# Blur, max pools and patch products on eight cores: halves in natural column order, one blur matrix, 8 by 8 patches

## The chip, the cores and the metric

The kernel runs on the 8 cores of one Trainium2 chip, the same program on each with other data, and no core talks to another. The time is that of the slowest core, in device microseconds (us). The engines of a core are named as in the profile: PE (TensorE, matrix products; PEld is its loading of weights), DVE (VectorE), ACT (ScalarE), POOL (GpSimd) and SP (SyncE, which here only issues DMAs). A name with a q, such as SPq, is the sequencer of that engine. SBUF is the memory on the core, PSUM the 8 banks that PE writes.

## The reference

The input x has 2 images of 256 channels of 128 x 128 pixels, float32. `_gn` subtracts the mean of a group of 8 channels and divides by its standard deviation.

```python
x = x + blur(_gn(x))        # each channel: 4 x 4 taps [1,3,3,1] x [1,3,3,1] / 64, columns and rows wrap around
y = _gn(x)
gap = mean(y, over the pixels)                        # one number a channel, 256 an image
s = relu(relu(gap @ w1.T + b1) @ w2.T + b2)           # one score a channel
q = clip(floor(s), 0, 5)
pool(k) = max over a k x k window of y, k = 1, 3, 5, 7, 9, 11, 13, no wrap
x = x + (s - q) * pool(q + 1) + (q + 1 - s) * pool(q) + y
```

So each channel needs the max pools of two neighbouring radii, and which two is known only when the scores are there. The scores need the mean and variance of all 256 channels of the image after the blur.

## The kernel before, in words

**Who does what.** A core owns 64 channels of one image. Its tensors have 128 partitions: partitions 0 to 63 hold the left 64 columns of the channels, 64 to 127 the right 64, transposed, so that a column of 128 pixels lies contiguous. The right half is mirrored: its column 0 is the image's last one. So in both halves buffer index 1 is the image's outer edge, index 0 a border of -1e38, and index 65 (`COLS + 1`) the first column of the other half.

**Loads.** SP issues all loads in a written order (`FIRST_LOADS`, `BLUR_LOADS`, `THEN_LOADS`): the own channels (`xt`, tensor `own`, 4 pieces), the blur matrix, then the blur's input (`xc`, tensor `shared`, 5 pieces) mixed with the first regions of other channels. Later regions are loaded by ACT (L568), six at most in flight or in use (`TILES`).

**Blur (L451 to L471).** 17 banks of 4 columns. A bank takes 5 tiles of 26 rows; the stationary operand is a tile of input pixels (116 pixels x 64 channels), the moving one the blur matrix. Left and right half have different matrices because of the mirror, so each product is done twice, at 64 columns of the array each. DVE scales a finished bank and adds it to `own` (`add_blur`, L682).

**Patch products (L473 to L486).** The statistics of the 192 channels of the image that other cores own are not got by blurring them. For each of 24 groups of 8 channels, a region of 35 x 38 pixels in each of 128 partitions, PE multiplies patches of 4 x 8 pixels (32 stationary columns) with their 7 x 14 neighbourhoods (98 moving ones), 32 patches a group, four side by side in the array. ACT packs the patches (L577) and takes the result (L583). `WOVEN` says after which blur banks a group's products stand in PE's program, the other groups follow the blur. At the end `weighted` comes from 98 products (L525, one for each place of the neighbourhood), on which the scores wait. An fp32 product is two records in the trace, and each has a weight load beside it.

**Max pools (L693 to L727, L830 to L840).** DVE makes radius 1 from `own` in 6 chunks of columns (`CUTS`), each along the columns (two `max` operations) and along the rows (two more). Radius r is made from radius r - 1 with one operation each way. Chunks go in the order 0 to 5; the along-columns step of the next chunk stands ahead of the along-rows step of the present one. Two buffers take turns, `pool_odd` and `pool_even` (which lies over `shared`). The last chunk needs the other half's column, which an exchange brings (L346, two DMAs by SP, issued when a radius is complete). Each radius from 1 to 5 is stored to a table in HBM (L359), all by SP and in program order; `TABLES_FIRST` says how many chunks are stored ahead of the exchange.

**Scores and end.** The steps of `work_out_score` stand between the chunks of radius 5, from its fourth chunk on (`SCORE_AFTER`). They end with the addresses (L813, L814) and four diagonal matrices (L828). Then POOL gathers the two chosen radii from the tables (L446, 8 gathers: four pieces of 16 columns, the larger radius and the smaller), in order. It first waits until every chunk of piece 0 is in the table, of all five radii. PE sums own values, the two gathers and radius 6 with the diagonals into PSUM (L541, in `OUT_ORDER`), for 40 columns; DVE does the other 24 (L869, L874); SP stores (L368).

## Time and profile before

| | us |
|---|---|
| median of 3 runs | 221.47 (220.33 to 221.78) |
| the profiled execution | 220.46 |
| its span, core 4, the slowest | 218.6 |
| spans of the other cores | 211.9 to 217.2 |
| PE busy | 126.4 (58%), 2492 products |
| DVE busy | 171.7 (79%) |
| ACT, POOL busy | 59.5, 38.5 |
| the chain that ended last | DVE 30%, PE 29%, DMA 20%, "issue" 13% |

Read it in stages: up to about 58 us loads and blur, up to 92 us radius 1, up to 174 us radii 2 to 5 with the scores, then the weighted sum and the stores. A wait "issue" is one for which the profile shows nothing that the engine waited for.

### The profile page before, as it was taken

The page shows a single profiled execution, that of the slowest core. Times are in us where ns is not written, and L with a number is a line of the kernel's source. Part 1 is how long each engine was busy: PE and PEld are TensorE (multiplying, and loading weights), DVE is VectorE, ACT ScalarE, POOL GpSimd, SP SyncE. Part 2 cuts the span into 40 slices and gives each one's busy share as a digit, 9 for nine tenths or more (in the row PEclk, how much of TensorE's full clock was granted, in tenths as well). Part 3 has the DMA queues.
Part 4 walks back from the last instruction along what each step waited for, and adds up shares of the span by engine and source line. Part 5 has one row for each costly group of instructions (what it writes and reads, how often), then busy time and mean ns, then how long its engine had stood idle before and what let it go on. Part 6 is the DMA issues. An engine that isn't in the chain of part 4 may idle for free.

```text
span 218.6 us, 5618 instructions; the slowest of 8 cores (211.9 to 218.6 us)
## 1 busy us (share of the span) xinstructions
PE 126.4 (58%) x2492; PEld 98.7 (45%) x2492; DVE 171.7 (79%) x183; ACT 59.5 (27%) x122; POOL 38.5 (18%) x88
## 2 busy tenths in 40 slices
PE   0000497939778889692653864541020199999980
PEld 0000496929768778581653854430020144444430
DVE  0456629952499999999999959999999999992460
ACT  2000002211454778963052370000001230013520
POOL 6778830000000000000000000000000287430000
PEclk9999999785999999978578596555555559999996
DMA  5999999999962566789999999999999379999996
GB/s 133 313 310 282 274 243 238 215 225 263 338 202 72 189 184 198 259 250 310 307 295 266 374 375 347 330 322 346 347 342 366 130 204 316 363 314 286 364 385 276
DMA packets 13160, 60.97 MB, mean 279 GB/s; under 512 B 2200, under 2 KB 3084, under 8 KB 9716
## 3 DMA queue, kind: packets, MB, share of 16 engines
q1 hardware_dynamic: 9392, 39.97, 58.2%
q10 hardware_dynamic: 2592, 12.26, 18.6%
q0 software_dynamic: 1152, 8.39, 12.3%
q8 instruction: 19, 0.31, 0.6%
q14 instruction: 5, 0.04, 0.1%
HBM read 35.12 MB, written 25.17 MB: 276 GB/s over the span
## 4 chain that ended last, share of the span: by engine, by line
DVE 30%; PE 29%; DMA 20%; issue 13%; SPq 4%; ACT 0%; DVEq 0%
DMA shared<-in_own_c 13%; PE conv_ps L541 11%; DVE along L706 10%; PE conv_ps L469 9%; DMA shared<-shared 8%; DVE pool_odd L721 7%; DVE shared L721 6%; PE pair_ps L483 3%; PE pair_ps L541 3%; DVE along L709 2%; PE shift_ps L541 2%; PE small_ps L541 2%; DVE own L682 1%; DVE pool_odd L724 1%; SPq L320 1%
## 5 line engine op out<-in xcount | busy, mean ns | idle before, releaser
L483 PE MATMUL pair_ps<-ring 128*32 128x98 f32 x1536 | 47.4, 288 | 21.2 <-issue 21.2
L483 PEld LDWEIGHTS pair_ps<-ring 128*32 128x32 f32 x1536 | 42.8, 130 | 24.2 <-issue 23.4
L446 POOL DMA_INDIRECT ring<-pool_tables,addr x8 | 15.1, 1883 | 151.8 <-DVE addr L814 143.7
L469 PE MATMUL conv_ps<-blur_mat,shared 116*64 116x78 f32 (+4 forms) x660 | 34.2, 267 | 9.1 <-issue 7.6
L469 PEld LDWEIGHTS conv_ps<-blur_mat,shared 116*64 116x64 f32 x660 | 31.9, 157 | 11.2 <-issue 10.6
L577 ACT ACTIVATE ring<-ring,neg_shift 128x1024 f32<-128x1024 f32 x24 | 28.5, 1189 | 29.2 <-DMA ring<-in_groups_x 28.8
L721 DVE TENSOR_TENSOR pool_odd<-along 128x1024 f32<-128x1024 f32 (+3 forms) x18 | 28.3, 1576 | 0.2
L706 DVE TENSOR_TENSOR along<-pool_odd 128x1024 f32<-128x1024 f32 (+3 forms) x18 | 28.1, 1576 | 0.1
L721 DVE TENSOR_TENSOR shared<-along 128x1024 f32<-128x1024 f32 (+3 forms) x18 | 28.1, 1574 | 0.0
L682 DVE SCALAR_TENSOR_TENSOR own<-conv_ps,own_r,own 128x512 f32<-128x512 f32 (+1 forms) x17 | 12.0, 723 | 14.2 <-PE conv_ps L469 14.2
L706 DVE TENSOR_TENSOR along<-shared 128x1024 f32<-128x1024 f32 (+3 forms) x12 | 18.7, 1573 | 2.4 <-DMA shared<-shared 2.4
L663 DVE BATCH_NORM_STATS2 bn<-own 128x6 f32<-128x512 f32 x16 | 9.9, 680 | 8.2 <-DMA own<-in_own_t 8.2
L874 DVE SCALAR_TENSOR_TENSOR own<-ring,col,own 128x1024 f32<-128x1024 f32 x6 | 7.4, 1283 | 8.5 <-DMA ring<-pool_tables,addr 8.5
L491 PE MATMUL small_ps<-own_mv,cst 128*128 128x1 f32 x2 | 0.6, 348 | 23.2 <-DVE own_mv L665 23.2
L590 ACT ACTIVATE shift_ps<-own,own_neg 128x512 f32<-128x512 f32 x16 | 11.1, 692 | 1.9 <-issue 1.0
L583 ACT COPY pairs<-pair_ps 128x98 f32<-128x98 f32 x24 | 5.5, 231 | 20.5 <-PE pair_ps L483 20.5
L632 ACT ACTIVATE own<-conv_ps,own_add 128x512 f32<-128x512 f32 x6 | 4.1, 687 | 25.3 <-PE conv_ps L541 25.3
L541 PE MATMUL conv_ps<-own,diag 128*128 128x512 f32 x12 | 8.5, 870 | 4.3 <-DVE diag L828 4.3
L491 PEld LDWEIGHTS small_ps<-own_mv,cst 128*128 128x128 f32 x2 | 0.5, 310 | 23.1 <-issue 23.1
L541 PE MATMUL conv_ps<-ring,diag 128*128 128x512 f32 x24 | 10.6, 592 | 0.0
L709 DVE TENSOR_TENSOR along<-along,own 128x1024 f32<-128x1024 f32 (+3 forms) x6 | 9.5, 1581 | 0.2
L724 DVE TENSOR_TENSOR pool_odd<-pool_odd,along 128x1024 f32<-128x1024 f32 (+3 forms) x6 | 9.5, 1580 | 0.2
(141 smaller groups left out, 121.6 us busy)
## 6 DMA issues: line engine op xcount, KB each, us to landing
ring<-in_groups_x ACTq DMA_DIRECT2D x18, 665.0 KB, 6.8
pool_tables<-pool_odd SPq DMA_DIRECT2D x6, 1024.0 KB, 16.3
pool_tables<-shared SPq DMA_DIRECT2D x4, 1024.0 KB, 20.7
ring<-in_groups_x SPq DMA_DIRECT2D x6, 665.0 KB, 34.7
shared<-in_own_c SPq DMA_DIRECT2D x3, 1120.0 KB
own<-in_own_t SPq DMA_DIRECT2D x3, 1024.0 KB, 9.9
pool_tables<-pool_odd SPq DMA_DIRECT2D x6, 512.0 KB, 13.1
pool_tables<-pool_odd SPq DMA_DIRECT2D x3, 768.0 KB, 18.9
```

Of the source, the lines that this page charges most:

```text
L446: pool.indirect_dma_start(gather_slot(n, i), None, tables[n].rearrange("r p w (h a) -> (r p w h) a", a=1), bass.IndirectOffsetOnAxis(addr[ ...
L469: mm = nc.tensor.matmul(dst[mine, first:outs, a:b], blur_in[:, n + ahead, r, mine], mat, start=(ahead == 0), stop=(ahead == 1 or outs == 1))
L483: mm = nc.tensor.matmul(dst[mine], packed[g % PACKS][:, n * PATCH:(n + 1) * PATCH], region[g % TILES][:, r:r + NR, c:c + NC], start=(turn ...
L541: return nc.tensor.matmul(out_ps[bank_no % len(out_ps)][:], diag[:, term, :], src, start=start, stop=stop)
L577: nc.scalar.activation(dst, src, ACT.Identity, bias=neg_shift[:, g:g + 1], accum_out=chan_sums[:, g:g + 1]).then_inc(pack_done, 1)
L590: nc.scalar.activation(squares, own[:, 1 + n * SQ:1 + (n + 1) * SQ], ACT.Square, bias=own_neg[:], accum_out=own_sq[:, n:n + 1]).then_inc(s ...
L663: ins = nc.vector.bn_stats(bn[:, n], flat[:, n * BN:(n + 1) * BN])
L682: stt(mine, conv_ps[n % CONV_RING][:, 0:(b - a) * H].rearrange("p (w h) -> p w h", h=H), own_r[:], mine, ALU.mult, ALU.add).then_inc(blurr ...
L706: k = stepped(tt(dst, src[:, a:b], src[:, a + 2:b + 2], ALU.max))
L709: k = stepped(tt(dst, dst, src[:, a + 1:b + 1], ALU.max))
L721: ins = tt(dst, src[:, :, 0:H], src[:, :, 2:H + 2], ALU.max)
L724: ins = tt(dst, dst, src[:, :, 1:H + 1], ALU.max)
```

## The change

Both halves now keep the image's column order. The left half's partner column is at index 65, the right half's at index 0, and the -1e38 borders are at the opposite ends. One blur matrix serves all 128 partitions. The blur covers 66 columns instead of 65 and takes 18 input tiles instead of 17 (of the last only one column). The exchange fills index 65 of one half and index 0 of the other, so chunk 0 and chunk 5 both need it: a table `ORDER` gives the order of the chunks by radius, with chunk 0 last in radii 2 to 5 and third in radius 6. Chunks are cut at 4, 16, 32, 48, 60 instead of 8, 16, 32, 48, 60. Patches are 8 x 8 (64 stationary columns, 11 x 14 = 154 moving, 16 a group). Radius 1 takes three operations at half length each way instead of two at full length. `xc2` to `xc4` are each loaded ahead of a region; five region buffers instead of six.

```diff
-BLUR_COLS = HALF + 1
+BLUR_COLS = HALF + 2
-XT_CUTS = [0, 16, 32, 48, 65]
+XT_CUTS = [0, 17, 33, 49, 61, 66]
-CUTS = [0, 8, 16, 32, 48, 60]
+CUTS = [0, 4, 16, 32, 48, 60]
+ORDER = {1: [0, 1, 2, 3, 4, 5], 2: [1, 2, 3, 4, 5, 0], 3: [1, 2, 3, 4, 5, 0], 4: [1, 2, 3, 4, 5, 0], 5: [1, 2, 3, 4, 5, 0], 6: [1, 2, 0, 3, 4, 5]}
-PR, PC = 4, 8
+PR, PC = 8, 8
-TILES = 6
+TILES = 5
-WOVEN = {5: 1, 7: 1, 9: 1, 11: 1, 12: 1, 13: 1, 14: 1, 15: 1, 16: 1}
+WOVEN = {4: 1, 6: 1, 8: 1, 10: 1, 12: 1, 14: 1, 15: 1, 16: 1}
-THEN_LOADS = ["region0", "xc2", "region1", "xc3", "region2", "xc4", "region3", "region4", "region5"]
+THEN_LOADS = ["xc2", "region0", "xc3", "region1", "xc4", "region2", "region3", "region4"]
-TABLES_FIRST = {1: 0, 2: 0, 3: 0, 4: 4, 5: 4}
+TABLES_FIRST = {1: 0, 2: 0, 3: 0, 4: 5, 5: 5}
...
             def exchange(buf):
-                for half in range(2):
-                    mine, other = slice(half * OWN, (half + 1) * OWN), slice((1 - half) * OWN, (2 - half) * OWN)
-                    sp.dma_start(buf[mine, COLS + 1], buf[other, COLS]).then_inc(neighbour_in, 16)
+                sp.dma_start(buf[0:OWN, COLS + 1], buf[OWN:P, 1]).then_inc(neighbour_in, 16)
+                sp.dma_start(buf[OWN:P, 0], buf[0:OWN, COLS]).then_inc(neighbour_in, 16)
...
-                for c in range(CHUNKS):
+                for place, c in enumerate(ORDER[radius]):
                     a, b = cut(c)
-                    if c == TABLES_FIRST[radius]:
+                    if place == TABLES_FIRST[radius]:
...
-                        for half in range(2):
-                            mine = slice(half * OWN, (half + 1) * OWN)
-                            mats = blur_mat[:, half].rearrange("p (o q) -> p o q", q=OROWS)
-                            mat = mats[:, TCOL:TCOL + outs - 1, 0:b - a] if ahead else mats[:, 0:outs, 0:b - a]
-                            mm = nc.tensor.matmul(dst[mine, first:outs, a:b], blur_in[:, n + ahead, r, mine], mat,
-                                                  start=(ahead == 0), stop=(ahead == 1 or outs == 1))
+                        tile = n + ahead
+
+                        filled = IROWS if tile + 1 == TILE_COLS else TPIX
+                        mats = blur_mat[0:filled].rearrange("p (o q) -> p o q", q=OROWS)
+                        mat = mats[:, TCOL:TCOL + outs - 1, 0:b - a] if ahead else mats[:, 0:outs, 0:b - a]
+                        mm = nc.tensor.matmul(dst[:, first:outs, a:b], blur_in[0:filled, tile, r], mat,
+                                              start=(ahead == 0), stop=(ahead == 1))
...
-                if c == CHUNKS - 1 and radius > 1:
+                if c in (0, CHUNKS - 1) and radius > 1:
                     dve.wait_ge(neighbour_in, 32 * (radius - 1))
-                k = stepped(tt(dst, src[:, a:b], src[:, a + 2:b + 2], ALU.max))
                 if radius == 1:
-                    dve.wait_ge(step, k)
-                    k = stepped(tt(dst, dst, src[:, a + 1:b + 1], ALU.max))
+
+                    even, odd = dst[:, 0:b - a:2], dst[:, 1:b - a:2]
+                    dve.wait_ge(step, stepped(tt(odd, src[:, a + 1:b:2], src[:, a + 2:b + 1:2], ALU.max)))
+                    dve.wait_ge(step, stepped(tt(even, src[:, a:b - 1:2], odd, ALU.max)))
+                    k = stepped(tt(odd, odd, src[:, a + 3:b + 2:2], ALU.max))
...
-                ins = tt(dst, src[:, :, 0:H], src[:, :, 2:H + 2], ALU.max)
                 if radius == 1:
-                    dve.wait_ge(step, stepped(ins))
-                    ins = tt(dst, dst, src[:, :, 1:H + 1], ALU.max)
-
+                    even, odd = dst[:, :, 0:H:2], dst[:, :, 1:H:2]
+                    dve.wait_ge(step, stepped(tt(odd, src[:, :, 1:H:2], src[:, :, 2:H + 1:2], ALU.max)))
+                    dve.wait_ge(step, stepped(tt(even, src[:, :, 0:H - 1:2], odd, ALU.max)))
+                    ins = tt(odd, odd, src[:, :, 3:H + 2:2], ALU.max)
+                else:
+                    ins = tt(dst, src[:, :, 0:H], src[:, :, 2:H + 2], ALU.max)
...
```

What stands where is shown at three places. First PE, around the products of the first woven group (`pair_ps<-ring`) amid the blur (`conv_ps<-blur_mat,shared`). Before:

```order
L469 MATMUL conv_ps<-blur_mat,shared 64x4x26 x2
L469 MATMUL conv_ps<-blur_mat,shared 64x3x26 x2
L469 MATMUL conv_ps<-blur_mat,shared 64x4x24 x2
L469 MATMUL conv_ps<-blur_mat,shared 64x3x24 x2
L483 MATMUL pair_ps<-ring 32x98 [waits pack_done]
L483 MATMUL pair_ps<-ring 32x98 x31
L469 MATMUL conv_ps<-blur_mat,shared 64x4x26 [waits blurred]
```

Now, one bank of the blur earlier:

```order
L480 MATMUL conv_ps<-blur_mat,shared 128x4x24
L480 MATMUL conv_ps<-blur_mat,shared 128x3x24
L494 MATMUL pair_ps<-ring 64x154 [waits pack_done]
L494 MATMUL pair_ps<-ring 64x154 x15
L480 MATMUL conv_ps<-blur_mat,shared 128x4x26 [waits xc_in2,blurred]
L480 MATMUL conv_ps<-blur_mat,shared 128x3x26
```

A blur bank has 10 products instead of 20, a group 16 instead of 32, and the first group stands ahead of the blur's sixth bank. PE's products in all: 1246 before (2492 records), 758 after.

Second, SP from the stores of radius 4 (`pool_tables<-shared`) through radius 5 (`pool_tables<-pool_odd`). Before:

```order
L359 DMA pool_tables<-shared 128x1024 [waits pool_chunk] x2
L359 DMA pool_tables<-shared 128x2048 [waits pool_chunk] x2
L346 DMA shared<-shared 64x128 [waits pool_chunk]
L346 DMA shared<-shared 64x128
L359 DMA pool_tables<-shared 128x1536
L359 DMA pool_tables<-shared 128x512
L359 DMA pool_tables<-pool_odd 128x1024 [waits pool_chunk] x2
L359 DMA pool_tables<-pool_odd 128x2048 [waits pool_chunk] x2
L346 DMA pool_odd<-pool_odd 64x128 [waits pool_chunk]
L346 DMA pool_odd<-pool_odd 64x128
L359 DMA pool_tables<-pool_odd 128x1536
L359 DMA pool_tables<-pool_odd 128x512
```

Now:

```order
L370 DMA pool_tables<-shared 128x1536 [waits pool_chunk]
L370 DMA pool_tables<-shared 128x2048 [waits pool_chunk] x2
L370 DMA pool_tables<-shared 128x1536 [waits pool_chunk]
L370 DMA pool_tables<-shared 128x512 [waits pool_chunk]
L356 DMA shared<-shared 64x128 [waits pool_chunk]
L357 DMA shared<-shared 64x128
L370 DMA pool_tables<-shared 128x512
...
L370 DMA pool_tables<-pool_odd 128x512 [waits pool_chunk]
L356 DMA pool_odd<-pool_odd 64x128 [waits pool_chunk]
L357 DMA pool_odd<-pool_odd 64x128
L370 DMA pool_tables<-pool_odd 128x512
```

Ahead of the exchange of radii 4 and 5 stand five stores of 60 columns instead of four of 48, and the one behind it is that of chunk 0.

Third, DVE behind the score's diagonals: the end of radius 5 (`pool_odd<-along`) and the start of radius 6. Before:

```order
L721 TENSOR_TENSOR pool_odd<-along 128x512 [waits table_out0_5,step]
L706 TENSOR_TENSOR along<-pool_odd 128x8x128 [waits pool_chunk] x2
L721 TENSOR_TENSOR shared<-along 128x1024 [waits table_out1_0,step]
L706 TENSOR_TENSOR along<-pool_odd 128x16x128 [waits pool_chunk]
L721 TENSOR_TENSOR shared<-along 128x1024 [waits table_out1_1,step]
L706 TENSOR_TENSOR along<-pool_odd 128x16x128 [waits pool_chunk]
```

Now:

```order
L848 TENSOR_SCALAR diag<-cst,col 128x128 x3
L744 TENSOR_TENSOR pool_odd<-along 128x512 [waits table_out0_0,step]
L726 TENSOR_TENSOR along<-pool_odd 128x12x128 [waits pool_chunk]
L726 TENSOR_TENSOR along<-pool_odd 128x16x128 [waits pool_chunk]
L744 TENSOR_TENSOR shared<-along 128x1536 [waits table_out1_1,step]
L726 TENSOR_TENSOR along<-pool_odd 128x4x128 [waits neighbour_in,pool_chunk]
```

The chunk that radius 5 finishes last, behind the diagonals, is chunk 0 instead of chunk 5; radius 6 takes up an exchanged column in its third step along the columns instead of its sixth.

## Rows read from the trace of the kernel before

**Rows 1.** Page, DMA queues: packets, MB, share of 16 engines.

```profile
q8 instruction: 19, 0.31, 0.6%
```

**Rows 2.** Timeline of DVE: start, us, line, operation, tiles, count, idle before.

```profile
19.91 2.47 DVE L663 BATCH_NORM_STATS2 bn<-own 128x6 f32<-128x512 f32 x4 [1.65 <-DMA own<-in_own_t]
...
29.38 0.75 DVE L682 SCALAR_TENSOR_TENSOR own<-conv_ps,own_r,own 128x512 f32<-128x512 f32 x1 [2.34 <-PE conv_ps L469]
...
40.85 1.23 DVE L706 TENSOR_TENSOR along<-own 128x1024 f32<-128x1024 f32 x1
...
57.58 0.75 DVE L682 SCALAR_TENSOR_TENSOR own<-conv_ps,own_r,own 128x512 f32<-128x512 f32 x1 [4.94 <-PE conv_ps L469]
58.37 2.29 DVE L706 TENSOR_TENSOR along<-own 128x2048 f32<-128x2048 f32 x1
...
90.17 0.69 DVE L709 TENSOR_TENSOR along<-along,own 128x512 f32<-128x512 f32 x1
...
92.29 0.17 DVE L743 MEMSET shared<- 128x128 f32 x1
```

**Rows 3.** Timeline of PE, blur and woven products.

```profile
36.49 4.96 PE L469 MATMUL conv_ps<-blur_mat,shared 116*64 116x104 f32 x80 [1.45 <-DMA shared<-in_own_c]
...
48.35 3.50 PE L469 MATMUL conv_ps<-blur_mat,shared 116*64 116x72 f32 x44 [3.81 <-issue]
...
68.01 1.77 PE L469 MATMUL conv_ps<-blur_mat,shared 116*64 116x104 f32 x40
69.72 1.58 PE L483 MATMUL pair_ps<-ring 128*32 128x98 f32 x64
```

**Rows 4.** Weight loads by form, 58 to 70 us, then 184 to 205 us: count, busy us, mean ns, idle.

```profile
L469 PEld LDWEIGHTS conv_ps<-blur_mat,shared 116*64 116x64 f32 x145 | 6.0, 136 | 2.0 <-issue 1.8
L483 PEld LDWEIGHTS pair_ps<-ring 128*32 128x32 f32 x145 | 3.3, 108 | 1.0 <-issue 0.8
...
L541 PEld LDWEIGHTS conv_ps<-ring,diag 128*128 128x128 f32 x16 | 3.0, 190 | 3.8 <-issue 3.8
```

**Rows 5.** Timeline of PE after the blur.

```profile
105.49 4.52 PE L483 MATMUL pair_ps<-ring 128*32 128x98 f32 x127 [5.98 <-issue]
...
142.27 2.21 PE L525 MATMUL pair_ps<-pair_w,pairs 128*32 128x3 f32 x128 [2.85 <-issue]
149.29 0.56 PE L525 MATMUL pair_ps<-pair_w,pairs 128*32 128x3 f32 x23 [4.81 <-issue]
```

**Rows 6.** Timeline of DVE, radii 3 to 5.

```profile
128.00 0.69 DVE L706 TENSOR_TENSOR along<-shared 128x512 f32<-128x512 f32 x1 [2.42 <-DMA shared<-shared]
...
167.32 0.68 DVE L706 TENSOR_TENSOR along<-shared 128x512 f32<-128x512 f32 x1
...
174.42 0.69 DVE L721 TENSOR_TENSOR pool_odd<-along 128x512 f32<-128x512 f32 x1
```

**Rows 7.** The exchange behind radius 4, then that behind radius 1.

```profile
L346 SPq DMA_DIRECT2D shared<-shared x2: 467/540/612, 150.1 to 150.6; - x2
...
DMA to landing us min/median/max: 9.8/12.4/14.9
...
DMA to landing us min/median/max: 3.4/4.5/5.7
```

**Rows 8.** Busy time by window: PE, PEld, DVE, ACT, POOL, PEclk, DMA share, GB/s.

```profile
128.00:150.00 22.00, 10.52 (x393) 9.70 (x381) 21.83 (x23) 2.68 (x8) 0.00 (x0) 0.61 1.02 338
165.50:175.00 9.50, 1.04 (x3) 0.94 (x4) 9.04 (x37) 1.74 (x2) 1.44 (x2) 0.50 0.56 228
```

**Rows 9.** Timelines of SP, POOL and PE at the start of the weighted sum.

```profile
176.59 1.25 SPq L359 DMA_DIRECT2D pool_tables<-pool_odd  x2
...
173.26 1.16 POOL L446 DMA_INDIRECT ring<-pool_tables,addr  x1 [143.67 <-DVE addr L814]
...
184.50 7.03 PE L541 MATMUL conv_ps<-ring,diag 128*128 128x512 f32 x16
```

**Rows 10.** The first gather: DMA from issue to landing.

```profile
DMA to landing us min/median/max: 8.1/8.1/8.1
```

94 lines of the change are left out of this document (53 added, 41 removed).

## The prediction

> **What bounds the kernel now.** I first read the spans, then the chain of waits, then the timelines of the engines on it, each for what ended the idle time. DVE is the thread. It idles for the blur up to 57.6 us, the longest time 4.94 us [rows 2]. From there it works almost without a gap through radius 1 (done at 92.3 us) and radii 2 to 5. The one gap on the way is the exchange behind radius 2, for which it idles 2.42 us up to 128.0 us [rows 6]. At 174.5 us the diagonals are ready and PE starts the weighted sum, which it does without a gap, own values first, gathered ones from 184.5 us [rows 9].
>
> Two things lie just beside that thread. DMA is saturated (share 1.02, 338 GB/s) through radius 4 and lets go only after 165.5 us [rows 8]. And PE pauses for something that the profile calls issue: 3.81 us amid the blur [rows 3], 5.98 us amid the patch products, 2.85 and 4.81 us amid the last ones [rows 5]. Between pauses lie 127 or 128 products, each with a weight load, so 256 instructions, and a queue that carries instructions moved 19 packets of 16 KB [rows 1]. I take the pauses for instruction loading: a stretch of 128 short products lasts 2.21 us and the next begins 7.0 us after it began.
>
> The Trainium skill, "Runtime: NRT & Kernel Launch", section "Instruction fetch mechanics", says that instructions come in blocks of 256 and that the fetch is hidden behind the rate of issue. By that rule fewer PE instructions would save nothing, and the sum below would lose the 3.81 us that I count in the head, giving about 229 us. The size of the block agrees with the trace; that it is hidden does not.
>
> **The head, to the end of radius 1.** The last piece of the own channels is 5 columns instead of 17, so one statistics operation instead of four (2.47 us) stands behind its landing [rows 2]; with one column more to load, PE starts about 1.5 us earlier. A full-clock blur bank takes 1.70 us now (68.01 to 69.72) and a group 1.58 us [rows 3].
>
> A new bank is 20 records that use the whole array. Streaming 512 columns takes 0.43 us a record (6.87 us for 16) [rows 9], 0.84 ns a column, so the bank's 20 records of 91 columns on average need 1.5 us. The weight loads of 32, 64 and 128 columns are 108, 136 and 190 ns long [rows 4]: 0.85 ns a column above a fixed part, 109 ns for 128 columns, more than the 76 ns of columns. Today a tile's load (54 ns) and columns (76 ns) would add up to 130 ns, but a bank takes 1.70 us for 20 such pairs, 85 ns. So loads hide under products and the longer of the two counts. The new bank then takes 20 x 109 ns = 2.2 us; between 1.5 us (loads cost nothing) and 3.7 us (nothing hides). I take 2.2. A new group: 32 records of 154 columns, two at a time, 2.07 us, with today's overhead 2.2.
>
> Four banks end about 35.5 us, since the first runs at a low clock and load-bound. Then banks 5 to 9 take 11.0 us, two groups 4.4 us. Region 1 now stands behind `xc3`, which I let cost 2 us of waiting. The ninth bank is ready at 52.9 us instead of 57.6: that is the 3.81 us pause, gone because the 340 records ahead of it now reach past the eleventh bank, and the earlier start, less the slower banks. Eight more banks and five groups take 28.6 us and a wait for region 2 about 1.3 us: the last bank is there at 82.8 us, the sixteenth at 78.4 us.
>
> DVE: an operation at half length of a 16-column chunk costs what 1024 elements cost, 1.23 us, and six of them 7.5 us against four of 2.29 us and their gaps, 9.3 us [rows 2]. Chunk 4 comes to 5.9 us, chunk 5 to 2.7 us (from 0.69 and 1.23 us). So DVE no longer sets this stage, PE does. Behind bank 16: 78.4 + 0.8 + 5.9 + 0.4 + 2.7 = 88.2, against 92.3: **-4.1 us**. Ends: -8 us with banks of 1.5 us, +3 us if PE's clock falls in the waits.
>
> No row shows operations with a stride of two elements. Below they cost as contiguous ones; above as if the skipped elements were read, 2.29 instead of 1.23 us, three half operations a chunk, about +9 us behind PE's waits. I take the lower end, as only the innermost step changes. The Trainium skill, "SBUF — State Buffer", says of its 16-byte lines that two hits a line keep full rate, which two floats at this stride give.
>
> **Radii 2 to 5.** Same columns, same operations, but the exchanged column is needed earlier. In radius 3 it is needed after 100 column steps instead of 108, each 0.143 us (2.29 us for 16 columns) [rows 2]: 1.1 us more on the 2.42 us wait, if the stores of radius 1 ahead of it move with DVE: **+1.2 us** (0 to +6; more regions are still to be loaded then).
>
> In radius 5 the margin is now 167.3 less 165.5 (issued 150.6, landed 14.9 later): 1.8 us [rows 6, 7]. It is needed 14.5 us behind radius 4 (100 column steps and the first score step) instead of 17.3 (167.3 less 150.0): -2.8. Ahead of it in SP's queue stand 12 columns more, 0.79 MB at 338 GB/s: -2.3 [rows 8]. A wait of **+3.3 us** results (0 to +7), directly in the score's path. Shorter covers between score steps and each radius starting behind its predecessor's last chunk: **+0.4 us**.
>
> Diagonals ready: 174.5 - 4.1 + 1.2 + 3.3 + 0.4 = 175.3 us.
>
> **The gathers.** This is the largest term. POOL's first gather starts at 173.26 us, 1.2 us ahead of the diagonals' end [rows 9]. It waits for all radii of chunks 0 and 1 in the table. Radius 5's chunk 0 is now made behind the diagonals, where chunk 5 was (174.4 us) [rows 6]. SP first issues two exchange DMAs, then this store: issued at 177.2 us in today's times [rows 9]. It lands 3.4 us later at best (an exchange on a half-idle queue) and up to 14.9 later [rows 7]; DMA is at 0.56 there [rows 8], so I take 3.4: 180.6 us. The first gather starts 7.3 us later. It takes 8.1 us to land [rows 10], so it landed at 181.4 with 3.1 us to spare: PE stalls **+4.2 us** between own and gathered values (+2.5 to +9). The cover gone is PE's own terms, 10 us; what is late next is the second and third gather, in step with the first. Radius 6's exchanged column is late too, but DVE waits for gathers at the end anyway: nothing. Not counted: the stores in front of the gathers get out of their way.
>
> **The sum** against the profiled execution, 220.5 us (1.9 us more than its span): 220.5 - 4.1 + 1.2 + 3.3 + 0.4 + 4.2 = **225.5 us**. That execution is 1.0 us under the median shown, 221.5 us. About 1% is what a measurement can tell.
>
> **Rivals.**
> - *Faster.* Banks take 1.5 us, both exchanges land in time, the gather's delay costs its least: -8 + 0.4 + 2.5 = -5.1, 215.4 us. For it: PE's pauses were long, and DVE's work is really less by 25% in radius 1. Against it: DMA is full from radius 2 on, so a faster DVE only finds its exchange late. 0.20.
> - *No change.* The head gains its 4, exchanges move with DVE, the gather costs 4: 220.8 us. 0.18.
> - *Patch products late.* 16 groups are left at 85 us; at half clock a group takes 4.3 us, to 154 us, then 308 short records with two pauses of 4.8 us, 15 us: `weighted` at 169 us. DVE wants it near 160 us. It decides when a group takes over 3.8 us. In place of the 3.3: +8, 230 us. For it: two groups take 4.52 us in places, and a new group has half as many columns again to stream [rows 5]. Against it: a block of instructions holds four groups now, and half clock all along is unlikely. 0.12.
> - *Stride.* Operations at stride two at the upper price: 234 us. 0.05.
> - Forecast: 0.45.
>
> Faster takes the first rival but for its edge: 0.19. Within 1% (218.3 to 222.7): the second and the forecast's lower edge: 0.20. Slower: 0.61. The range of 8 in 10 leaves out the stride and half of the fast case: 217 to 230.5. Since cases of both signs count, the forecast's own range is 222.5 to 229.
>
> **What would show it.** Right: no issue pause before the ninth bank; PE's records of a bank 2.2 us apart at full clock; DVE waits for PE in radius 1, which ends near 88 us; a wait of 3 to 4 us for the exchange in both radius 3 and radius 5; a gap of about 4 us on PE behind its own terms, released by a gather. Wrong: a bank at 1.5 us, no wait in radius 5, or a first gather that lands before PE has done its own terms; a `weighted` on which DVE waits.

## The result: 14% slower, where 2% was forecast

The changed kernel takes 250.76 us in the median of ten runs (249.28 to 255.63), the kernel before 219.93 us beside it (218.27 to 221.78): 1.139 times as long, with a 95% interval of 1.134 to 1.144. In some executions the cores of one half of the chip run some per cent slower; ratios leave these out, and where too few others are left for a ratio, medians of all are told. The forecast was 225.5 us, its range 217 to 230.5. Slower was right; the size was not.

The profiled execution spans 246.4 us on core 0, against 218.6 us before. Its 27.8 us more lie in three stages: radius 1 ends 3.8 us later (96.1 against 92.3 us, where 88.2 was forecast); from there to the diagonals it takes 17.3 us more (done 195.6 against 174.5 us); and the rest takes 6.7 us more (50.8 against 44.1 us).

**The head.** PE's timeline of the changed kernel (start and length in us, line, tiles, shapes, count, idle time before it):

```profile
23.88 17.32 PE L480 MATMUL conv_ps<-blur_mat,shared 116*128 116x104 f32 x80
41.38 4.52 PE L480 MATMUL conv_ps<-blur_mat,shared 116*128 116x104 f32 x20
45.83 3.27 PE L494 MATMUL pair_ps<-ring 128*64 128x154 f32 x32
49.03 4.68 PE L480 MATMUL conv_ps<-blur_mat,shared 116*128 116x104 f32 x40
53.65 2.35 PE L494 MATMUL pair_ps<-ring 128*64 128x154 f32 x32
91.61 10.39 PE L494 MATMUL pair_ps<-ring 128*64 128x154 f32 x128
```

A bank is 20 records. From the first patch group on, two banks take 4.68 us, 117 ns a record, and a group 2.35 us; 2.2 us each were forecast. But the first four banks take 17.32 us, 4.33 us each and 217 ns a record, and the fifth 4.52 us: nearly twice as long for the same records. The kernel before took 8.53 us for its first four banks, and only the first of them was slow (about 3 us, the third 1.55):

```profile
25.96 8.53 PE L469 MATMUL conv_ps<-blur_mat,shared 116*64 116x104 f32 x160
```

Lengths nearly twice as long would fit the lower of PE's two clock levels, 1.2 and 2.4 GHz. The windows do not show it: their columns are as in [rows 8] (PEclk third from the end), and the granted clock stands at 1.00, the upper level, in both kinds of stretch.

```profile
24.00:41.00 17.00, 17.00 (x82) 17.00 (x81) 6.76 (x14) 0.26 (x1) 6.83 (x7) 1.00 1.02 229
49.00:53.60 4.60, 4.60 (x42) 4.54 (x40) 4.21 (x5) 0.00 (x0) 0.00 (x0) 1.00 0.99 297
61.00:98.00 37.00, 37.00 (x390) 34.89 (x388) 30.63 (x37) 17.66 (x41) 0.00 (x0) 0.95 0.33 105
```

So what makes the five banks slow stays open. DMA is as busy in the fast stretch (0.99) as in the slow one (1.02).

The last of these lines shows a second thing. From 61 to 98 us PE is busy all the time, and DMA moves 105 GB/s at a share of 0.33: it has little to load, as the region buffers come free only when PE has used them. Before, the same stretch had PE at 30.4 us and DMA at 190 GB/s. The loads that are missing there come later, on top of the stores.

**The radii.** DVE's timeline of the changed kernel, its waits and the end of the score:

```profile
96.12 0.17 DVE L762 MEMSET shared<- 64x128 f32 x1
130.23 0.69 DVE L726 TENSOR_TENSOR along<-shared 128x512 f32<-128x512 f32 x1 [1.75 <-DMA shared<-shared]
148.65 2.29 DVE L744 TENSOR_TENSOR shared<-along 128x2048 f32<-128x2048 f32 x1 [1.41 <-DMA pool_tables<-shared]
155.10 0.69 DVE L726 TENSOR_TENSOR along<-pool_odd 128x512 f32<-128x512 f32 x1 [4.15 <-DMA pool_odd<-pool_odd]
184.86 0.69 DVE L726 TENSOR_TENSOR along<-shared 128x512 f32<-128x512 f32 x1 [11.52 <-DMA shared<-shared]
194.74 0.88 DVE L848 TENSOR_SCALAR diag<-cst,col 128x128 f32<-128x128 f32 x4
```

Before, the one wait of this kind was 2.42 us [rows 6]. Now DVE waits 1.75, 4.15 and 11.52 us for exchanged columns (radii 3, 4 and 5) and 1.41 us for a store, 18.8 us in all: 16.4 of the 17.3 us. SP's queue shows why (start, time in it, line, tiles, count):

```profile
135.58 13.22 SPq L370 DMA_DIRECT2D pool_tables<-pool_odd  x6
148.85 10.16 SPq L370 DMA_DIRECT2D pool_tables<-shared  x5
159.29 1.74 SPq L356 DMA_DIRECT2D shared<-shared  x1
197.39 0.59 SPq L370 DMA_DIRECT2D pool_tables<-pool_odd  x1
```

SP spends 13.2 us on radius 3's six stores, up to 5.2 us on one, though their chunks are all there: the queue takes no more. Before, these six took 5.5 us. The five of radius 4 are issued as their chunks come, at 0.3 to 0.6 us each. The exchange behind radius 4 is issued in time, at 159.3 us, but its column lands only at 184.8. Before, its second half was issued at 150.6 us and landed 14.9 us later [rows 7]; now that takes 23.7 us, and 19.5 to 24.5 us on the eight cores. The last region is packed at 151.9 us instead of 129.8, so until then region loads and stores share the engines.

**The end.** Radius 5's chunk 0 is stored at 197.39 us, behind the diagonals, and POOL's first gather starts at 201.36. PE pauses for it:

```profile
208.72 8.69 PE L552 MATMUL conv_ps<-ring,diag 128*128 128x512 f32 x16 [2.17 <-DMA ring<-pool_tables,addr]
```

It is 2.17 us on core 0 and 1.67 to 3.43 us on the eight cores, where 4.2 us was forecast. The same sixteen products took 7.03 us before [rows 9]. From 206 to 243 us core 0's granted clock is 0.81, and it was 0.97 from 184 to 217 us before. The products of the weighted sum take 7.1 us more in all on this core, and what follows the last of them is 2.7 us shorter; with the pause that makes up this stage.

### The profile page after: what moved, and what is told of

The parts are those of the page before. It is cut to its first block, busy times and chain, and to the rows that moved or that the text cites. A ratio compares the mean times of both kernels' runs of the same rounds, so it can differ in the third digit from the quotient of the medians.

```text
span 246.4 us, 3689 instructions; the slowest of 8 cores (233.4 to 246.4 us)
## 1 busy us (share of the span) xinstructions
PE 172.9 (70%) x1516; PEld 139.4 (57%) x1516; DVE 166.3 (67%) x198; ACT 60.8 (25%) x122; POOL 38.4 (16%) x87
## 4 chain that ended last, share of the span: by engine, by line
PE 41%; DMA 32%; DVE 18%; issue 5%; SPq 2%; ACT 0%; DVEq 0%; POOLq 0%
PE conv_ps L480 19%; DMA shared<-shared 15%; PE conv_ps L552 9%; DMA pool_odd<-pool_odd 7%; PE pair_ps L494 6%; DMA own<-in_own_t 6%; DVE along L726 5%; DMA ring<-pool_tables,addr 3%; PE pair_ps L552 3%; DVE shared L744 2%; DVE bn L674 2%; DVE pool_odd L744 2%; SPq L356 1%; PE small_ps L552 1%; PE shift_ps L552 1%
## 5 line engine op out<-in xcount | busy, mean ns | idle before, releaser
L494 PE MATMUL pair_ps<-ring 128*64 128x154 f32 x768 | 68.9, 347 | 13.0 <-ACT ring L594 13.0
L494 PEld LDWEIGHTS pair_ps<-ring 128*64 128x64 f32 x768 | 63.0, 163 | 16.6 <-ACT ring L588 15.4
L480 PE MATMUL conv_ps<-blur_mat,shared 116*128 116x104 f32 (+6 forms) x340 | 51.4, 320 | 0.0
L480 PEld LDWEIGHTS conv_ps<-blur_mat,shared 116*128 116x128 f32 (+1 forms) x340 | 49.8, 234 | 2.2 <-issue 1.3
L726 DVE TENSOR_TENSOR along<-pool_odd 128x1536 f32<-128x1536 f32 (+2 forms) x18 | 28.1, 1575 | 4.1 <-DMA pool_odd<-pool_odd 4.0
L744 DVE TENSOR_TENSOR shared<-along 128x1536 f32<-128x1536 f32 (+2 forms) x18 | 28.1, 1572 | 0.0
L726 DVE TENSOR_TENSOR along<-shared 128x1536 f32<-128x1536 f32 (+2 forms) x12 | 18.7, 1576 | 12.1 <-DMA shared<-shared 12.1
L744 DVE TENSOR_TENSOR pool_odd<-along 128x1536 f32<-128x1536 f32 (+2 forms) x12 | 18.8, 1573 | 0.0
L594 ACT COPY ring<-pair_ps 128x154 f32<-128x154 f32 x24 | 6.6, 276 | 27.0 <-PE pair_ps L494 27.0
L552 PEld LDWEIGHTS conv_ps<-ring,diag 128*128 128x128 f32 x24 | 5.7, 241 | 11.6 <-issue 7.5
```

What stands on the lines that cost most here:

```text
L480: mm = nc.tensor.matmul(dst[:, first:outs, a:b], blur_in[0:filled, tile, r], mat, start=(ahead == 0), stop=(ahead == 1))
L494: mm = nc.tensor.matmul(dst[mine], packed[g % PACKS][:, n * PATCH:(n + 1) * PATCH], region[g % TILES][:, r:r + NR, c:c + NC], start=(turn ...
L552: return nc.tensor.matmul(out_ps[bank_no % len(out_ps)][:], diag[:, term, :], src, start=start, stop=stop)
L594: nc.scalar.copy(pairs[:, g], pair_ps[g % 2][:, 0:NEAR]).then_inc(pairs_out, 1)
L726: k = stepped(tt(dst, src[:, a:b], src[:, a + 2:b + 2], ALU.max))
L744: ins = tt(dst, src[:, :, 0:H], src[:, :, 2:H + 2], ALU.max)
```

## The theories and the experiments

**Theory 1**: the blur with 128 columns to load a record, and the slow pace at which PE begins it, is the main cause. **Theory 2**: the patches of 8 by 8 with one region buffer less. **Theory 3**: the order of the chunks, with the exchange behind five stores and chunk 0 last. **Theory 4**: DMA as a whole is the limit, so that what one wait gives up another takes. A fifth came up on the way: a **lock** between DVE and POOL.

They ran in five groups, each on one chip with runs of the kernel before between, whose medians were 223.8 us (narrow blur, small patches, exchange on POOL, pairs alone), 222.6 (the next three and the large patches alone), 225.1 (order, order with pairs, exchange first, pairs with the exchange on POOL), 223.0 (first hold, all three parts) and 223.6 us (second hold). Ratios and differences are to the kernel before in the same group.

### The changed kernel with narrow blur products

```diff
-  mm = nc.tensor.matmul(dst[:, first:outs, a:b], blur_in[0:filled, tile, r], mat,
-                        start=(ahead == 0), stop=(ahead == 1))
+  for half in range(2):
+      mine = slice(half * OWN, (half + 1) * OWN)
+      mm = nc.tensor.matmul(dst[mine, first:outs, a:b], blur_in[0:filled, tile, r, mine], mat,
+                            start=(ahead == 0), stop=(ahead == 1))
```

> The changed kernel, with only the blur's products halved in width again: each of the 340 wide records (weights of 128 columns) becomes two of 64 columns, left and right half side by side in the array, with the one blur matrix for both. Theory 1 (the wide weight load costs the time): in the changed kernel the first four banks take 17.3 us instead of 8.5, since a record is bound by its weight load and PE stays at its low clock level until the first patch products; here they take about 8.5 us, full-clock banks 1.7 us instead of 2.34, radius 1 ends 8 to 12 us earlier and the time falls by 10 us or more, to 240 us or less. Theory 2 (the 8 x 8 patches and the late regions cost it): the head gets shorter, but the exchange waits grow by nearly as much, time 246 to 250 us. Theory 3 (the exchange behind the stores costs it): as theory 2, 246 to 251 us.

238.7 us (234.7 to 242.8), 12 us below the changed kernel's 250.8, though on another chip; by the medians 1.067 of the kernel before, against 1.139. PE's timeline has the banks of before again, 40 records each:

```profile
23.86 3.24 PE L482 MATMUL conv_ps<-blur_mat,shared 116*64 116x104 f32 x40
27.40 4.85 PE L482 MATMUL conv_ps<-blur_mat,shared 116*64 116x104 f32 x120 [0.30 <-DMA shared<-in_own_c]
```

Only the first bank is slow, three take 4.85 us. Radius 1 ends at 89.2 us, 6.9 us earlier than in the changed kernel, and the diagonals are ready at 186.8 us, 8.8 us earlier. The last region is packed 7 us earlier, at 144.7 us, and still the waits for exchanges stay: 3.75, 4.25 and 9.01 us, 17.0 us together against 17.4.

```profile
176.05 0.69 DVE L728 TENSOR_TENSOR along<-shared 128x512 f32<-128x512 f32 x1 [9.01 <-DMA shared<-shared]
```

Theory 1 holds for the head and for some 12 us; it does not carry the rest. And the late regions of a slow PE are at most a small part of what makes DVE wait for exchanges.

### The changed kernel with small patches

```diff
-PR, PC = 8, 8
+PR, PC = 4, 8
```

> The changed kernel, with only the patches back at 4 x 8 pixels (32 products of 32 stationary and 98 moving columns a group instead of 16 of 64 and 154). Theory 1: the wide blur stays, so the first four banks still take 17.3 us; a group takes 1.5 us instead of 2.3, time falls by 3 to 6 us, to 245 us. Theory 2: regions are freed sooner, the DMA backlog behind radius 1 is smaller, the exchange waits (18.8 us in the changed kernel) fall to half, time 236 to 241 us. Against both: PE has 2300 records again, so pauses for instructions come back and may eat all of it, 248 to 252 us.

1.094 (1.087 to 1.102) times the kernel before, 243.2 us. The first four banks still take 17.32 us and the waits for exchanges and for a store are 18.8 us together, as in the changed kernel; radius 1 ends at 94.3 us. PE's pauses for issue are back with the larger number of products (2.3 to 6.0 us). So the patches cost something there, at most 4% (the profiled executions, 244.2 and 248.4 us, say 1.7%), and not by the waits.

### The changed kernel with the exchange on POOL's queue

```diff
-  exchange(pool_buf[buf])          # SP, behind the wait for the radius
+  pool.wait_ge(pool_chunk, radius * CHUNKS)
+  pool.dma_start(buf[0:OWN, COLS + 1], buf[OWN:P, 1]).then_inc(neighbour_in, 16)
+  pool.dma_start(buf[OWN:P, 0], buf[0:OWN, COLS]).then_inc(neighbour_in, 16)
```

> The changed kernel, with only the exchange of columns moved from SP's queue, where it lies behind the table stores, to POOL's own queue. Theory 3 (order in the queue): exchanges land in 2 to 6 us, the waits of 1.8, 4.2 and 11.5 us in radii 3, 4 and 5 go, and the time falls by 12 us or more, to 238 us or less. Theory 4 (DMA as a whole is the limit, the exchange only shows it): DVE runs ahead, then waits for table stores before it can overwrite a buffer (1.4 us of such waits in the changed kernel), and the gathers wait for the stores; the time falls by 6 us at most.

1.102 (1.084 to 1.119), 247.6 us, span 246.6. No wait for an exchange above 0.6 us is left and the diagonals are ready at 186.2 us, 9.4 us earlier. But the first gather starts at 199.5 us, only 1.9 us earlier; PE pauses 10.47 us for it, and DVE waits for gathers instead:

```profile
222.07 1.32 DVE L896 SCALAR_TENSOR_TENSOR own<-ring,col,own 128x1024 f32<-128x1024 f32 x1 [12.85 <-DMA ring<-pool_tables,addr]
```

The spans (246.6 and 246.4 us) show no gain, the ratios (1.102 against 1.139) one of 3%. So most of the wait that was removed has moved to the gathers, as theory 4 has it; that none of it arrives is not shown.

### The kernel before with radius 1 by shared pairs

```diff
-  k = stepped(tt(dst, src[:, a:b], src[:, a + 2:b + 2], ALU.max))   # radius 1: then the middle column
+  tt(odd, src[:, a + 1:b:2], src[:, a + 2:b + 1:2], ALU.max)
+  tt(even, src[:, a:b - 1:2], odd, ALU.max)
+  tt(odd, odd, src[:, a + 3:b + 2:2], ALU.max)
```

> The kernel before, with only radius 1 made by shared pairs: three operations at half length each way instead of two at full length. All theories: DVE saves up to 2 us a 16-column chunk, about 7 us in radius 1; half operations at stride two cost what contiguous ones of the same count cost (1.23 us for 1024 elements). If DVE is the thread, radius 1 ends 3 to 6 us earlier, of which the exchange behind radius 2 takes back 1 to 3 us: time 2 to 4 us lower, 216 to 218 us. If DMA is the limit from radius 2 on, no change, 219 to 221 us.

221.9 us (218.5 to 227.2) beside 223.8: no difference that can be told. Radius 1 ends at 91.1 us, 1.2 us earlier, and the wait for the exchange grows from 2.4 to 3.15 us.

### The kernel before with wide blur products

```diff
-  for half in range(2):
-      mine = slice(half * OWN, (half + 1) * OWN)
-      mats = blur_mat[:, half].rearrange("p (o q) -> p o q", q=OROWS)
-      mm = nc.tensor.matmul(dst[mine, first:outs, a:b], blur_in[:, n + ahead, r, mine], mat,
+  mats = blur_mat[:, 0].rearrange("p (o q) -> p o q", q=OROWS)
+  mm = nc.tensor.matmul(dst[:, first:outs, a:b], blur_in[:, n + ahead, r], mat,
                         start=(ahead == 0), stop=(ahead == 1 or outs == 1))
```

The inputs' taps are symmetric, so one matrix serves the mirrored half too.

> The kernel before, with only the blur's products made 128 columns wide: one product of all 128 channels instead of two of 64, with the one matrix (the taps are symmetric, so the matrices of both halves hold the same numbers). Theory 1 (the wide weight load): the first four banks take 17 us at 4.3 us each instead of 8.5, a bank at full clock 2.34 instead of 1.70; radius 1 ends 6 to 10 us later and the regions follow; time 9 to 15 us over before. Rival (the fewer instructions pay): the pause of 3.8 us amid the blur goes and makes up for it; within 3 us of before.

1.040 (1.029 to 1.050), 231.7 us. PE's timeline:

```profile
24.93 17.32 PE L467 MATMUL conv_ps<-blur_mat,shared 116*128 116x104 f32 x80
42.42 8.79 PE L467 MATMUL conv_ps<-blur_mat,shared 116*128 116x104 f32 x40
53.91 5.32 PE L467 MATMUL conv_ps<-blur_mat,shared 116*128 116x104 f32 x40
60.68 4.69 PE L467 MATMUL conv_ps<-blur_mat,shared 116*128 116x104 f32 x40
```

Here two more banks run before the first patch group (at 51.1 us), and they are slow too; the next two are nearly there, then 2.34 us a bank. POOL does nothing from 42.5 to 51 us, so it does not make them slow. Radius 1 ends at 98.2 us, 5.9 us later than before, and the diagonals are ready at 180.9 us, 6.4 us later: the loss goes straight through, and the one wait for an exchange is 2.91 us. The slow stretch ends with the first patch group in every kernel with a wide blur. By itself the wide blur costs 4%.

### The kernel before with the loads of the blur ahead of the regions

```diff
-THEN_LOADS = ["region0", "xc2", "region1", "xc3", "region2", "xc4", "region3", "region4", "region5"]
+THEN_LOADS = ["xc2", "region0", "xc3", "region1", "xc4", "region2", "region3", "region4", "region5"]
```

> The kernel before, with only the order of the loads changed: xc2, xc3 and xc4 each ahead of a region. PE gets xc2 about 2.8 us earlier, but the regions 1 and 2 later by 4 us; the products of the first groups stand in PE's program amid the blur, so banks 8 and up come later: within 2 us of before by both theories; over 3 us slower if the patch products' place in the program carries the loss.

226.6 us (222.2 to 227.3) beside 222.6; the profiled execution spans 220.3 us against 218.6. Radius 1 ends at 94.1 us and the wait for the exchange is 1.76 us. The fastest execution, 222.2 us, is level with the kernel before: nothing, or up to 2%.

### The changed kernel without wide blur, large patches and fewer buffers

```diff
-TILES = 5
+TILES = 6
```

with `region5` in the loads again, patches of 4 by 8 and blur products of 64 columns as above.

> The changed kernel with three of its parts undone: blur products of 64 columns, patches of 4 x 8, six region buffers. What is left of the change is the natural column order with its chunk order and exchanges, radius 1 by shared pairs, the order of the loads and the order of the patch groups in the blur. Theories 1 and 2 together: PE and the regions are as before, time within 4 us of before plus 3 to 5 us for the late first gather, 224 to 229 us on the scale of before at 221. Theory 3 (chunk order and exchanges carry most of it): over 232 us.

1.070 (1.060 to 1.081), 237.1 us. Radius 1 ends at 88.4 us, 3.9 us earlier than before, and the last region load is issued at 119.8 us against 117.4 before; and still DVE waits 6.61 us (radius 3) and 8.67 us (radius 5) for the exchange, and PE 5.28 us for the first gather. Half of the loss is in the order of the chunks, in the columns' layout or in what else is left of the change. Against 238.7 us with narrow blur alone, small patches and a sixth buffer bring next to nothing.

### The kernel before with the change's order of chunks

```diff
-CUTS = [0, 8, 16, 32, 48, 60]
+CUTS = [0, 4, 16, 32, 48, 60]
+ORDER = {1: [0, 1, 2, 3, 4, 5], 2: [1, 2, 3, 4, 5, 0], 3: [1, 2, 3, 4, 5, 0],
+         4: [1, 2, 3, 4, 5, 0], 5: [1, 2, 3, 4, 5, 0], 6: [1, 2, 0, 3, 4, 5]}
-TABLES_FIRST = {1: 0, 2: 0, 3: 0, 4: 4, 5: 4}
+TABLES_FIRST = {1: 0, 2: 0, 3: 0, 4: 5, 5: 5}
```

> The kernel before with the change's order of chunks alone: cuts at 0, 4, 16, ...; radii 2 to 5 take chunk 0 last, radius 6 third; the exchange behind radius 4 and 5 is issued after five stores. Columns stay mirrored, so only the last chunk needs an exchanged column, and blur, patches, buffers and loads are those of before. Theory 3 (order and exchange carry what the other parts do not, 15 us): DVE waits over 4 us for the exchange in radius 5 and the weighted sum pauses 2 to 5 us at the first gather, since radius 5's chunk 0 is stored last: 5 to 7% slower than before, 232 to 238 us. Rival (the order costs only the late gather, the rest is the natural columns or chance): no wait over 3 us for an exchange, about 1.5% slower, 224 to 227 us.

1.055 (1.037 to 1.072), 235.1 us. Nothing else is changed, and both waits of the forecast are there, on DVE:

```profile
129.33 0.69 DVE L708 TENSOR_TENSOR along<-shared 128x512 f32<-128x512 f32 x1 [3.81 <-DMA shared<-shared]
173.13 0.69 DVE L708 TENSOR_TENSOR along<-shared 128x512 f32<-128x512 f32 x1 [6.45 <-DMA shared<-shared]
183.01 0.87 DVE L830 TENSOR_SCALAR diag<-cst,col 128x128 f32<-128x128 f32 x4
```

and the pause at the first gather, on PE:

```profile
197.44 8.83 PE L546 MATMUL conv_ps<-ring,diag 128*128 128x512 f32 x16 [4.29 <-DMA ring<-pool_tables,addr]
```

The gather's pause is 4.29 us on this core, the slowest, and 2.2 to 4.3 us on the eight (4.2 forecast); the wait in radius 5 is 6.45 us (3.3 forecast), the diagonals are ready at 183.9 us, 9.4 us late. The exchange behind radius 4 takes 19.9 us to land (the longest of its two halves), where 14.9 us was carried over from the kernel before:

```profile
DMA to landing us min/median/max: 16.6/18.2/19.9
```

It takes 17.9 to 20.7 us on the seven cores for which the trace has it, 8.8 to 14.9 us before. Late regions are not the reason everywhere: on core 4 the last region is packed at 127.3 us, earlier than the 129.8 us of before, and the exchange takes 20.4 us. While DMA is as busy as before, it moves less; core 4 from 134 to 150 us, before and now:

```profile
134.00:150.00 16.00, 8.09 (x278) 7.50 (x278) 16.00 (x12) 0.48 (x2) 0.00 (x0) 0.50 1.02 331
134.00:150.00 16.00, 5.27 (x222) 4.69 (x214) 15.97 (x12) 0.24 (x1) 0.00 (x0) 0.61 1.03 301
```

On the eight cores it is 331 to 350 GB/s before and 295 to 317 now. Why the same bytes take longer in this order stays open. Theory 3 is shown for 5.5%.

### The same with radius 1 by shared pairs

Both edits above, in the kernel before.

> The kernel before with the change's order of chunks and radius 1 by shared pairs. Theory 3 with DMA as the limit (theory 4): what radius 1 by pairs gives in the head (about 1.5 us) is given back as a longer wait for the exchange, so the time is that of the order alone within 1%. Rival: the gain of the head stays, 1 to 2 us below the order alone.

1.043 (1.029 to 1.057), 232.4 us. Radius 1 ends at 90.7 instead of 93.4 us; the two waits grow to 5.31 and 7.14 us, from 10.26 to 12.45 us together, and the diagonals are ready at 183.4 instead of 183.9 us. Of 2.7 us gained in the head 0.5 arrive. The times' intervals overlap, so they do not decide; the two traces speak for theory 4.

### The exchange behind radius 4 ahead of its stores

```diff
-TABLES_FIRST = {1: 0, 2: 0, 3: 0, 4: 5, 5: 5}
+TABLES_FIRST = {1: 0, 2: 0, 3: 0, 4: 0, 5: 5}
```

in the changed kernel with narrow blur, small patches and six buffers.

> The changed kernel with blur products 64 columns wide, patches of 4 by 8 and six region buffers (237.1 us, waits of 6.6 and 8.7 us for the exchange), and the exchange behind radius 4 issued ahead of that radius' stores instead of after five of them. Theory 3 in its form that the five stores ahead in the queue make the wait in radius 5: that wait falls by 4 us or more, to under 4.5 us; stores of radius 4 land later but none is waited for before radius 6; 232 to 234 us. Theory 4 (DMA moves what it moves, whatever the order): the wait falls in radius 5, but the pause for the first gather grows by as much, or the wait in radius 5 stays over 6 us: 236 to 239 us.

1.063 (1.050 to 1.077), 237.5 us, against 237.1 with the five stores first. The exchange's second half lands 5.2 to 10.4 us after its issue on the eight cores, and the wait in radius 5 is gone altogether, from 8.67 us; the diagonals are ready at 178.9 instead of 184.7 us. But PE's pause for the first gather is 6.18 us instead of 5.28, DVE waits 6.81 us for gathers, and the time is the same.

```profile
194.96 10.22 PE L554 MATMUL conv_ps<-ring,diag 128*128 128x512 f32 x16 [6.18 <-DMA ring<-pool_tables,addr]
```

Theory 3 is right on what makes the wait, theory 4 on what it is worth there.

### Radius 1 by pairs and the exchange on POOL's queue, in the kernel before

The edit to radius 1 and that to the exchange, as above.

> A version that might beat both: the kernel before with radius 1 by shared pairs and the exchange of the middle columns issued from POOL's queue, where no store stands in front of it. If the exchange waits only behind its queue: DVE's waits for it (2.4 us before, 3.15 us with radius 1 by pairs) are gone, diagonals ready at 171 us or earlier, 217 to 219 us against about 221. If DMA is the limit (theory 4): the stores or gathers come later in exchange and the time is 220 to 222 us.

235.2 us (231.9 to 237.3) beside 225.1: 4 to 5% slower, when the diagonals are ready at 170.0 us, 4.5 us earlier than before, and no exchange is waited for. POOL's timeline of core 0 has the cause:

```profile
170.90 1.02 POOL L434 DMA_DIRECT2D pool_odd<-pool_odd  x2 [24.00 <-DVE pool_odd L731]
172.23 17.16 POOL L447 DMA_INDIRECT ring<-pool_tables,addr  x1 [0.31 <-issue]
189.70 1.01 POOL L447 DMA_INDIRECT ring<-pool_tables,addr  x1 [0.30 <-issue]
```

The first gather is one instruction of 17.16 us, on all eight cores, where it took 1.16 us before; DMA moves nothing in two of the forty slices meanwhile. DVE's maxima of radius 6 run back to back from 170.5 us, and what follows them starts so:

```profile
188.60 3.68 DVE L875 SCALAR_TENSOR_TENSOR own<-shared,col,own 128x1024 f32<-128x1024 f32 x3
```

The gather ends at 189.39 us, 0.8 us after DVE went over from the maxima to these.

### Patches of 8 by 8 and five buffers in the kernel before

```diff
-PR, PC = 4, 8
+PR, PC = 8, 8
-TILES = 6
+TILES = 5
```

> The kernel before, with only the patches at 8 x 8 (64 stationary, 154 moving columns, 16 products a group) and five region buffers, since six do not fit beside the larger tensors. Theory 2 (patches and regions): a group takes 2.3 us instead of 1.5, the regions are loaded 10 us later, the exchange waits grow from 2.4 to over 8 us: time 6 to 12 us over before. Rival: the blur is only held back by 0.8 us a group, PE no longer pauses for instructions, regions keep pace: within 3 us of before.

`region5` leaves the loads with the sixth buffer, and the 98 products at the end stay four side by side in the array.

231.8 us (231.4 to 235.7) beside 222.6, which I first put down to the patches. But radius 1 ends at 90.7 us and the diagonals are ready at 175.0, as before. On POOL, core 0, the second gather is the long one:

```profile
173.79 1.16 POOL L446 DMA_INDIRECT ring<-pool_tables,addr  x1 [142.04 <-DVE addr L814]
175.25 18.82 POOL L446 DMA_INDIRECT ring<-pool_tables,addr  x1 [0.30 <-issue]
194.38 1.08 POOL L446 DMA_INDIRECT ring<-pool_tables,addr  x1 [0.30 <-issue]
```

So it is on cores 4 and 5 (18.86 and 18.78 us); on the other five it takes 1.20 to 1.74 us. It ends 0.7 us after DVE went over from the maxima of radius 6 to the next operations, on core 0 and on core 4. Cores 0, 4 and 5 span 233.6, 227.4 and 224.1 us, the others 215.6 to 220.5. Hence the theory of a lock: POOL's gather finds no opening while DVE's maxima run back to back, and whether it slips in is chance.

### A hold, raised too early

```diff
+  if k == 1:
+      pool.sem_inc(two_issued, 1)        # POOL, behind its second gather
+  if radius == POOLS:
+      dve.wait_ge(two_issued, 1)         # DVE, ahead of radius 6
```

> The kernel before with patches of 8 by 8 and five region buffers, and DVE holding radius 6 until POOL has issued its first two gathers (a semaphore that POOL raises behind the second). Lock theory (POOL's gather gets no opening while DVE's maxima run back to back, and whether it slips in is chance): no gather instruction over 4 us on any core, all cores' spans within 214 to 221 us, time 220 to 224 us against 231.8 without the hold. Rival (the patches or the five buffers cost the 4%): gathers short, but still 230 us or more.

> The kernel before with radius 1 by shared pairs, the exchange on POOL's queue and DVE's hold before radius 6. Lock theory: the first gather takes about 1.2 us instead of 17.2 and the weighted sum has its gathers in time: DVE starts radius 6 some 4 us later, which is hidden in its wait for the gathers; 216 to 220 us against about 222 and against 235.2 without the hold. Rival (queueing the exchange ahead of the gathers on POOL costs the 17 us by itself): the first gather stays over 10 us and the time at 232 us or more.

> A version that might beat both: the kernel before with radius 1 by shared pairs and DVE's hold before radius 6. The hold takes away the runs in which one core's gather is caught (about 230 us), and costs 0.6 us of DVE where nobody waits. Expected 219 to 221.5 us, 0.5 to 1.5% under the kernel before; if the head's gain is eaten by the exchange in radius 3, within 0.5% of it.

With the large patches 227.1 us (221.6 to 231.5); on core 5 DVE goes on at 169.3 us without a gap, and the second gather, which starts at 169.88 us, still takes 18.20 us. The semaphore behind it had risen before it started, so there it held nothing: a miss of the edit. With pairs alone 222.0 us, 0.995 (0.990 to 1.001), one gather of 18.90 us on core 4 in its profile. With pairs and the exchange on POOL, where DVE did wait 1.92 us for it on every core, the first gather takes 1.03 us on every core and the time is 217.9 us, 0.983 (0.975 to 0.992). There the lock's expectation was met, and its rival, that queueing the exchange on POOL costs the 17 us, is out. The maxima begin there some 0.3 us after the first gather has started, not behind its end.

### The hold behind a small fill

```diff
-      pool.sem_inc(two_issued, 1)
+      nc.gpsimd.memset(behind[:], 0.0).then_inc(two_issued, 1)
```

> The kernel before with patches of 8 by 8, five region buffers, and DVE starting radius 6 only when a small fill on POOL behind the second gather is done. Lock theory: no gather instruction over 4 us on any core, DVE idles some 1 to 1.5 us ahead of radius 6, no core's span over 222 us; 221 to 225 us. Rival (the patches or the five buffers cost 4%): gathers short, still over 228 us. If a gather of 18 us is still seen, the lock is not with the maxima of radius 6.

> The kernel before with radius 1 by shared pairs, the exchange on POOL's queue, and DVE starting radius 6 only when a small fill on POOL behind the second gather is done. The first hold gave 0.983 of the kernel before with gathers of 1.0 us. DVE starts radius 6 some 2.3 us later than there and ends its maxima near 195 us on the slowest core, still ahead of the third chunk's gathers at 202 us: 217 to 219 us, 1 to 2.5% under the kernel before. If the later radius 6 holds up PE's last terms, 219 to 221 us.

With the large patches 220.8 us (220.3 to 224.2) beside 223.6 for the kernel before. No gather takes over 3.1 us on any core. On core 0 DVE idles 0.96 us for it:

```profile
171.87 2.36 DVE L710 TENSOR_TENSOR along<-pool_odd 128x1024 f32<-128x1024 f32 x2 [0.96 <-POOL behind L451]
```

So some 11 us of the patches' 231.8 were the caught gather (an estimate, from medians on two chips), and patches of 8 by 8 with five buffers cost nothing that can be told in the kernel before. With pairs and the exchange on POOL 217.7 us (216.2 to 220.7), **0.982 (0.970 to 0.995)** of the kernel before: with the first hold's 0.983 the fastest here. Its diagonals are ready at 168.8 us, no exchange is waited for, and DVE gives back 4.07 us to the hold under the cover of its wait for gathers.

### All three parts together, columns still mirrored

Order of chunks, wide blur, large patches and five buffers, in the kernel before.

> The kernel before with the change's order of chunks, blur products 128 wide, patches of 8 by 8 and five region buffers; columns stay mirrored, radius 1 as before, loads as before. If these parts carry the slowdown (slow PE ahead of the patches, late regions in the way of stores, exchanges and chunk 0 behind them): the first four banks take about 4.3 us each, waits for exchanges over 10 us together, 245 to 254 us. Rival (the natural columns or the loads' order carry a part of their own): under 243 us, the product of the single parts without the patches, 1.04 times 1.055.

1.126 (1.117 to 1.136), 249.9 us, against 1.139 of the whole change. DVE's waits:

```profile
106.53 0.17 DVE L743 MEMSET shared<- 128x128 f32 x1
141.55 0.69 DVE L706 TENSOR_TENSOR along<-shared 128x512 f32<-128x512 f32 x1 [2.90 <-DMA shared<-shared]
162.05 0.69 DVE L706 TENSOR_TENSOR along<-pool_odd 128x512 f32<-128x512 f32 x1 [1.30 <-DMA pool_odd<-pool_odd]
191.26 0.69 DVE L706 TENSOR_TENSOR along<-shared 128x512 f32<-128x512 f32 x1 [10.96 <-DMA shared<-shared]
```

They are near the changed kernel's waits, 11 us of them in radius 5. But radius 1 ends at 106.5 us here, 10.4 us later than in the changed kernel. So the 1% by which the changed kernel is slower is a net: pairs, loads' order, natural columns and an earlier first patch group together gain 10 us in the head and lose it again behind.

## Why the prediction failed

The sum had 5.0 us more than before, the spans have 27.8. Of the 22.8 us between them 7.9 lie in the head, 11.9 in DVE's waits on the way to the diagonals, 2.5 behind the diagonals and 0.5 elsewhere. So two steps failed: the first four banks, and the waits for exchanged columns in radii 4 and 5.

What the parts cost, all against the kernel before: the order of chunks 5.5% alone, the wide blur 4.0% alone, the large patches nothing alone (with the hold). In the changed kernel, with its order and natural columns:

| | patches 4 by 8 | patches 8 by 8 |
|---|---|---|
| narrow blur | 1.070 (six buffers) | 1.067 (medians) |
| wide blur | 1.094 | 1.139 |

The large patches cost nothing beside a narrow blur and 4% beside the wide one; the wide blur costs 2% beside small patches and 7% beside large ones. The spans of the four profiles (234.5, 236.7, 242.1 and 246.4 us) show less of this: 2.2 us for the patches beside the narrow blur, 4.3 us beside the wide one. That both meet in PE's stretch from 61 to 98 us is argued: a group takes 2.35 instead of 1.58 us [rows 3], and PE, which idled 6.6 of 37 us there before, has nothing left; no run separates a group's length from the rest. The table's first corner, 1.070, is 1.5% above the order alone and 2.6% above order with pairs (1.043); natural columns with their exchange both ways, edge loads and the loads' order were not tested apart.

Point by point:

- **A bank of 2.2 us, a group of 2.2 us.** Right: 2.34 and 2.35 us at the full level. The longer of load and columns counts.
- **The first four banks by 35.5 us.** This step failed first: 41.2 us. I let only the first bank be slow, as it was with narrow products; all were, and the fifth too, until the first patch group. "+3 us if PE's clock falls in the waits" was the end of the range; PE did not wait, and the granted clock read 1.00. The term was -4.1 us and came out at +3.8. The rest of the head was near: the ninth bank is ready at 60.6 us, 7.7 us later than forecast, and radius 1 ends 7.9 us later.
- **No pause for issue before the ninth bank.** Right. Pauses of 2.63 and 6.48 us follow among the last products, harmless, since what they delay is not waited for. The Trainium skill, "Runtime: NRT & Kernel Launch", section "Instruction fetch mechanics", has the fetch hidden behind issue; the pauses of 2.3 to 6.0 us that small patches brought back, with 17 instruction packets instead of 12, speak against it here.
- **Half operations at stride two cost as contiguous ones.** Right: 1.23 us for 1024 elements in the changed kernel too.
- **Radius 3's exchange +1.2 us.** Near: the order alone gives +1.4 (3.81 us less 2.42). In the changed kernel it is 1.75 us in all, less than before; that its later DVE hides it is argued.
- **Radius 5's exchange +3.3 us.** The step that failed most: +6.45 us with the order alone, 11.52 in the changed kernel, and 4.15 us in radius 4, which had no term. I took issue and landing from the kernel before (150.6 us, 14.9 us) and moved them by the bytes of 12 columns, 2.3 us. The landing itself grew, to 19.9 us with the order alone and 23.7 us in the changed kernel, beyond the bound of +7. With the order alone it grew on core 4 too, whose regions came no later than before; and when narrow products brought the changed kernel's regions 7 us earlier, that took 0.4 us off the waits. So late regions are at most a small part. Issuing the exchange ahead of the five stores took the whole wait away, so their being in front of it in the queue is what it waits for; why they take longer in this order stays open.
- **The first gather +4.2 us.** Right in mechanism and size with the order alone: 4.29 us. In the changed kernel it is 1.7 to 3.4 us, on core 0 because PE's own terms, which cover part of the delay, take 10.9 instead of 9.2 us.
- **The patches' products.** Not the bound: group_sums did not wait. Their rival had the right place to look at, PE's load after the blur, but not what waits for it: not the score, the region loads waited for PE.
- **The clock at the end.** Not in the sum. PE's products of the last stage take 7.1 us more on core 0, of which 4.4 us arrive in its span. With the order alone the slowest core has 0.92 from 198 to 231 us; what sets it stays open.

## What to carry to other kernels

Do not carry a transfer's landing time over from the trace before, if the traffic in front of it moves: a copy of 32 KB behind megabytes of stores took 8.8 to 14.9 us to land, and 17.9 to 20.7 us once one more store stood in front and the chunks came in another order. Removing such a wait need not pay: in both trials the next transfer, the first gather, was waited for longer instead. Do not take a new product's steady pace for its pace at the start; here the first banks took nearly twice as long. And when single cores are ten microseconds late at random, look on POOL for one gather that lasts twenty times as long as its brothers, before blaming the edit.

## What the chip showed beyond that

**A gather can be caught behind DVE.** Gathers of 17.2 us (all eight cores), 18.8 us (three of eight), 18.2 and 18.9 us (one of eight each) ended 0.7 to 0.8 us after some 18 us of back-to-back maxima on DVE, on the cores looked at. Gathers take 0.9 to 3.2 us otherwise (once 5.9), also below such maxima, and once DVE waits for the fill, none of the first two takes over 1.3 us on any of sixteen cores. What decides whether one is caught is not shown. The Trainium skill, "SBUF — State Buffer", section "SBUF: two separate sides", describes an exclusive lock on a port pair that DVE and GpSimd share, held by a DVE operation with two SBUF inputs against a GpSimd operation that reads SBUF, with the loser fully blocked for that instruction. The maxima have two such inputs and the gather reads its addresses there, so the trace fits; but it was blocked over a dozen instructions, not one, and the operations after the maxima, with two SBUF inputs too, let gathers pass in 0.93 to 1.12 us.

**A semaphore raised behind a gather rises before it is done**: DVE, which waited for it, went on 18.8 us before the caught gather of 18.2 us ended. One raised by a small fill behind the gather rose only after it.

**PE's records can be twice as long while the granted clock reads 1.00**: 217 against 117 ns for the same products, and weight loads of 333 against 192 ns, for 22 us on end, 26 us where the first patch group came later. Narrow products in the same place were slow for one bank of 3.2 us only.
